# First layer's down weights issued in the mixing stage, small weights of all layers in the first norm

**Profile.** One profiled execution on the slowest core, in us unless ns is written; L12 is line 12 of the kernel. 1 busy time (PEld: TensorE's weight loads), 2 busy tenths in 40 slices (PEclk: granted clock), 3 DMA queues, 4 the chain that ended last, 5 costly groups with the idle time before them and its releaser, 6 DMA issues. The chain is left out here.

```text
span 1776.2 us, 29586 instructions
## 1 busy us (share of the span) xinstructions
PE 1304.4 (73%) x9162; PEld 710.9 (40%) x9162; DVE 1205.1 (68%) x2860; ACT 773.1 (44%) x1818; POOL 510.1 (29%) x431
## 2 busy tenths in 40 slices
PE   2357881398666556638758968759999999998997
PEld 2135650234522222412218822225555555555433
DVE  4677879442499999797754577677666666666433
ACT  0015551022433233238852378716666666666232
POOL 0545558130266666305640045610000000000000
PEclk9999995599899899868979988869999999999998
DMA  5252101103621220054224422111001010000100
GB/s 182 58 174 96 30 19 40 37 23 101 200 83 71 71 82 29 10 173 91 68 76 115 132 60 51 39 41 30 25 16 28 16 28 20 20 25 17 42 0 24
DMA packets 105244, 108.49 MB, mean 61 GB/s; under 512 B 16007, under 2 KB 85159, under 8 KB 104423
## 3 DMA queue, kind: packets, MB, share of 16 engines
q1 hardware_dynamic: 97991, 92.76, 17.1%
q0 software_dynamic: 7168, 14.69, 2.8%
HBM read 67.42 MB, written 31.59 MB: 56 GB/s over the span
## 5 line engine op out<-in xcount | busy, mean ns | idle before, releaser
L898 DVE TENSOR_REDUCE negmax<-ps 128x1 f32<-128x1024 f32 (+7 forms) x256 | 184.2, 750 | 64.3 <-PE ps L821 36.5
L864 ACT ACTIVATE probs<-ps,negmax 128x1024 f32<-128x1024 f32 (+7 forms) x256 | 187.7, 739 | 39.6 <-DVE negmax L898 39.2
L1966 ACT ACTIVATE probs<-masked,negmax 128x256 f32<-128x256 f32 (+1 forms) x256 | 143.9, 562 | 135.2 <-DVE negmax L2032 130.1
L1543 POOL TENSOR_TENSOR drive<-du,b_spread 128x1024 f32<-128x1024 f32 x64 | 150.4, 2354 | 144.5 <-DMA b_spread<-b_rows 77.3
L1493 PE MATMUL ps<-read,ident 128*128 128x512 f32 x256 | 127.8, 622 | 49.0 <-DVE read L1569 49.0
L821 PE MATMUL ps<-Q,K 128*128 128x512 bf16 (+3 forms) x384 | 119.3, 368 | 55.7 <-ACT probs L864 41.0
L1565 DVE TENSOR_TENSOR_SCAN state<-ps,drive 128x1024 f32<-128x1024 f32 x64 | 146.3, 2286 | 5.5 <-POOL drive L1543 5.5
L1894 PE MATMUL ps<-ident,probs 128*128 128x128 f32 x640 | 121.2, 287 | 31.0 <-ACT farT L1974 30.5
L1528 ACT ACTIVATE ps<-delta,A 128x1024 f32<-128x1024 f32 x64 | 71.6, 1118 | 164.0 <-DVE state L1565 164.0
L961 POOL MEMSET combT<- 128x2048 bf16 x1 | 1.8, 1805 | 457.2 <-POOLq L1774 457.2
L2032 DVE CUSTOM_DVE_ANT_0 masked<-ps,mask 128x256 f32<-128x256 f32 (+1 forms) x256 | 121.9, 476 | 1.1 <-PE ps L1881 1.1
(11 more groups left out here) (356 smaller groups left out, 2795.3 us busy)
## 6 DMA issues: line engine op xcount, KB each, us to landing
b_spread<-b_rows SPq DMA_DIRECT2D x32, 512.0 KB, 3.5
dispatch<-zero_rows SPq DMA_DIRECT2D x17, 512.0 KB, 7.7
xb<-dispatch SPq DMA_DIRECT2D x34, 256.0 KB, 3.2
results<-yo SPq DMA_DIRECT2D x34, 256.0 KB, 2.4
w<-in_L_w SPq DMA_DIRECT2D x32, 256.0 KB, 3.7
VR<-V SPq DMA_DIRECT2D x256, 32.0 KB, 1.9
qk_parts<-parts SPq DMA_DIRECT2D x8, 384.0 KB, 4.2
Q<-qk_parts SPq DMA_DIRECT2D x48, 64.0 KB
```

What stands on the lines that cost most here:

```text
L864: nc.scalar.activation(probs[:, u % PR, jt * P:T], src, ACT.Exp, bias=negmax[:, u % PR:u % PR + 1], accum_out=total[:, u % PR:u % PR + 1]) ...
L898: nc.vector.tensor_reduce(negmax[:, u % PR:u % PR + 1], src, AX.X, ALU.max, negate=True).then_inc(mx, 1)
L1543: nc.gpsimd.tensor_tensor(drive[:, n % 2, k, :], t.du[:, k, b * T:(b + 1) * T], bsp[:, n % RING, :], ALU.mult).then_inc(drived, 1)
L1966: nc.scalar.activation(probs[qt % 2][h][:, 0:m], masked[h][:, 0:m], ACT.Exp, bias=negmax[:, u:u + 1], scale=-1.0, accum_out=total[:, u:u + ...
```

**Starting point.**

- time, median of 3 runs: 1786.06 us (1785.15 to 1786.19)
- time of the profiled execution: 1778.03 us
- its span in the trace: 1776.2 us
- its mean granted TensorE clock: 0.918 of full speed
- busy: PE, DVE, ACT, POOL: 1304.4, 1205.1, 773.1, 510.1 us
- busy tenths of DVE in the first four of 40 slices (44.4 us each): 4, 6, 7, 7
- DMA busy tenths in these slices: 5, 2, 5, 2

**Computes.**

```python
x = L0_attn_x
xn = _layernorm(x, axis=-1)
x = x + _L0_attn_ref(xn, ...) + _L0_ffn_ref(xn, ...)   # mixing of 16 heads per token; 8 gated experts, top 2
xn = _layernorm(x, axis=-1)
x = x + _L1_attn_ref(xn, ...) + _L1_ffn_ref(xn, ...)   # state-space scan; switch experts, top 1
xn = _layernorm(x, axis=-1)
x = x + _L2_attn_ref(xn, ...) + _L2_ffn_ref(xn, ...)   # causal attention; 32 gated experts, top 4
xn = _layernorm(x, axis=-1)
x = x + _L3_attn_ref(xn, ...) + _L3_ffn_ref(xn, ...)   # dilated attention; 32 hashed experts, top 4
return x
```

```python
D, F, E, K = (128, 344, 8, 2)
logits = xt @ Ws + bs
topk_w, topk_idx = jax.lax.top_k(logits, K)
topk_w = jax.nn.softmax(topk_w, axis=-1)
...
h = jax.nn.silu(jnp.einsum('td,edf->tef', xt, Wg)) * jnp.einsum('td,edf->tef', xt, Wu)
y = jnp.einsum('tef,efd->ted', h, Wd)
```

**Patch.** Setup keeps only the loads of x and the identity. The other small loads are issued by SyncE in the first norm; those that the first layer reads still count on the old semaphore, eleven that only later layers read on a new one, which SyncE waits for in the mixing stage. The 43 pieces of the down weights are issued at the head of SyncE's stream in the mixing stage and no longer in routing. `A` is passed to each norm.

```diff
--- before.py
+++ after.py
@@ -102,25 +102,6 @@
         def _(sp):
             sp.dma_start(g.x[:], A["x"].rearrange("(i p) d -> p i d", p=P)).then_inc(loaded, 16)
             sp.dma_start(g.ident[:], A["ident"]).then_inc(loaded, 16)
-            sp.dma_start(g.wr[0][:], A["L0_wr"]).then_inc(g.const, 16)
-            sp.dma_start(g.br[0][:], A["L0_br"]).then_inc(g.const, 16)
-            sp.dma_start(g.iota[:], A["L2_iota"]).then_inc(g.const, 16)
-            sp.dma_start(g.token[:], A["L1_token"]).then_inc(g.const, 16)
-            sp.dma_start(g.tri[:], A["L1_tri"]).then_inc(g.const, 16)
-            sp.dma_start(g.ones[:], A["L1_ones"]).then_inc(g.const, 16)
-            for e in range(0, 32, ES):
-                sp.dma_start(g.restart[:, e:e + ES, :], A["L1_restart"]).then_inc(g.const, 16)
-            sp.dma_start(g.wr[1][:], A["L1_wr"]).then_inc(g.const, 16)
-            sp.dma_start(g.wscan[:], A["L1_wo"]).then_inc(g.const, 16)
-            sp.dma_start(g.wr[2][:], A["L2_wr"]).then_inc(g.const, 16)
-            sp.dma_start(g.br[2][:], A["L2_br"]).then_inc(g.const, 16)
-            sp.dma_start(g.wqk[:], A["L2_wqk"]).then_inc(g.const, 16)
-            sp.dma_start(g.bqk[:], A["L2_bqk"]).then_inc(g.const, 16)
-            sp.dma_start(g.wv[:], A["L2_wv"]).then_inc(g.const, 16)
-            sp.dma_start(g.bv[:], A["L2_bv"]).then_inc(g.const, 16)
-            sp.dma_start(g.wh[:], A["L3_wh"]).then_inc(g.const, 16)
-            sp.dma_start(g.wkeys[:], A["L3_wkeys"]).then_inc(g.const, 16)
-            sp.dma_start(g.scale[:], A["L3_scale"]).then_inc(g.const, 16)
             sp.wait_ge(loaded, 32)
 
         @block.vector
@@ -130,7 +111,7 @@
             dve.wait_ge(copied, 1)
 
 
-def residual_norm(nc, g, first, last):
+def residual_norm(nc, g, A, first, last):
 
     s = open_scope(nc, g)
     ps = g.ps
@@ -148,6 +129,29 @@
         xturned = s.sem("ln_xturned")
         xcopied = s.sem("ln_xcopied")
         block = s.ctx.enter_context(nc.Block())
+
+        @block.sync
+        def _(sp):
+            if first:
+                sp.dma_start(g.wr[0][:], A["L0_wr"]).then_inc(g.const, 16)
+                sp.dma_start(g.br[0][:], A["L0_br"]).then_inc(g.const, 16)
+                sp.dma_start(g.iota[:], A["L2_iota"]).then_inc(g.const, 16)
+                sp.dma_start(g.token[:], A["L1_token"]).then_inc(g.const, 16)
+                sp.dma_start(g.tri[:], A["L1_tri"]).then_inc(g.const, 16)
+                sp.dma_start(g.ones[:], A["L1_ones"]).then_inc(g.const, 16)
+                for e in range(0, 32, ES):
+                    sp.dma_start(g.restart[:, e:e + ES, :], A["L1_restart"]).then_inc(g.const, 16)
+                sp.dma_start(g.wr[1][:], A["L1_wr"]).then_inc(g.later, 16)
+                sp.dma_start(g.wscan[:], A["L1_wo"]).then_inc(g.later, 16)
+                sp.dma_start(g.wr[2][:], A["L2_wr"]).then_inc(g.later, 16)
+                sp.dma_start(g.br[2][:], A["L2_br"]).then_inc(g.later, 16)
+                sp.dma_start(g.wqk[:], A["L2_wqk"]).then_inc(g.later, 16)
+                sp.dma_start(g.bqk[:], A["L2_bqk"]).then_inc(g.later, 16)
+                sp.dma_start(g.wv[:], A["L2_wv"]).then_inc(g.later, 16)
+                sp.dma_start(g.bv[:], A["L2_bv"]).then_inc(g.later, 16)
+                sp.dma_start(g.wh[:], A["L3_wh"]).then_inc(g.later, 16)
+                sp.dma_start(g.wkeys[:], A["L3_wkeys"]).then_inc(g.later, 16)
+                sp.dma_start(g.scale[:], A["L3_scale"]).then_inc(g.later, 16)
 
         @block.tensor
         def _(pe):
@@ -2434,6 +2438,8 @@
 
         @block.sync
         def _(sp):
+            wloaded[2](sp)
+            sp.wait_ge(g.later, LATER_CONSTANTS)
             sp.wait_ge(mix.loaded, mix.all_loaded)
             sp.wait_ge(wloaded[0], 16 * wloaded[1])
             for half in range(2):
@@ -2790,6 +2796,7 @@
         g.bv = g.sb("bv", [P, P])
         g.maskb = g.sb("maskb", [P, P], BF16)
         g.const = g.sem("constants_loaded")
+        g.later = g.sem("later_constants_loaded")
         setup(nc, g, A)
         scratch = dict(scratch, b_rows=b_rows, dispatch0=dispatch0, results0=results0, dispatch2=dispatch2, results2=results2)
         early = open_scope(nc, g)
@@ -2798,17 +2805,18 @@
             g.scan = {n: early.sb(n, list(W[n].shape), BF16 if n == "seln" else F32) for n in SCAN_WEIGHTS}
             g.scan_loaded = early.sem("scan_weights_loaded")
             for n, layer in enumerate(layers[:2]):
-                residual_norm(nc, g, first=(n == 0), last=False)
+                residual_norm(nc, g, A, first=(n == 0), last=False)
                 LAYERS[layer](nc, g, A, scratch)
         clear_semaphores(nc, g.used)
         for layer in layers[2:]:
-            residual_norm(nc, g, first=False, last=False)
+            residual_norm(nc, g, A, first=False, last=False)
             LAYERS[layer](nc, g, A, scratch)
-        residual_norm(nc, g, first=False, last=True)
+        residual_norm(nc, g, A, first=False, last=True)
         finish(nc, g, out)
 
 
-CONSTANTS = 16 * (17 + 32 // ES)
+CONSTANTS = 16 * (6 + 32 // ES)
+LATER_CONSTANTS = 16 * 11
 SCAN_WEIGHTS = ("win", "convk", "convb", "wxdt", "wxbc", "wdt", "bdt", "alog", "seln", "D")
 BLOCKS0 = 40
 BLOCKS2 = 96
@@ -2849,11 +2857,13 @@
             mixing.load(sp)
             for k, name in enumerate(("wg", "wu")):
                 sp.dma_start(w[:, k], W[name].rearrange("p f n -> p (f n)")[:, 0:EXPERTS * HIDDEN]).then_inc(wloaded, 16)
+
+        def load_down_weights(sp):
             for e, j, at, row, m in pieces:
                 sp.dma_start(wd[at:at + m, j, e, :], W["wd"][row % P:row % P + m, row // P, :]).then_inc(wloaded, 16)
 
         route_to_slots(nc, g, 0, r, EXPERTS, TOP, BLOCKS0, dispatch, load_weights)
-        mix_and_experts(nc, g, r, mixing, w, wd, (wloaded, 2 + len(pieces)), HIDDEN, EXPERTS, BLOCKS0, dispatch, results,
+        mix_and_experts(nc, g, r, mixing, w, wd, (wloaded, 2 + len(pieces), load_down_weights), HIDDEN, EXPERTS, BLOCKS0, dispatch, results,
                         g.rows0_sent, g.rows0_back, back,
                         scratch["dispatch2"].rearrange("(p i) d -> p (i d)", p=P), weights(A, 1))
 
```

**After the run.** Faster: a run takes 1.4% less time than it did.

| | before | after |
|---|---|---|
| time, median | 1785.61 us (1782.75 to 1786.19, 4 runs) | 1758.51 us (1756.60 to 1764.49, 4 runs) |
| ratio | | 0.9858, 95% interval 0.9836 to 0.988 |
| span of the profiled execution | 1776.2 us | 1758.5 us |

By the ratio the kernel became 25.4 us faster (21.4 to 29.3: the ratio's distance from 1 times 1785.61). The two profiled executions lie only 17.7 us apart, though: the profiled execution of the kernel before, at 1778.03 us, was a fast one against its median.

The account below looks back on a forecast made before the run. The prediction took SyncE's issuing of loads to bound the setup and routing stages while compute engines had finished. Gains of 5.0 + 13.9 = 18.9 us took 1786.1 to 1767.2 us, range 1762 to 1772.

Parts of the forecast that it names:

- Setup: Setup stage: without SyncE's small loads it ends with the identity's cast, so the norm starts at 8.24, 5.0 us less.
- The moved issues: First norm stage: 21 small-load issues need about 9.9 us of its 11.6 us, staying hidden by less than 2 us.
- Routing: Routing stage: without the 43 down-weight issues, mixing begins some 0.6 us after VectorE's slots, 13.9 us less.
- The feared collision: Start of mixing: down-weight transfers crowd the indirect stores, 56 us become 75 or more, losing 19 us; no separate chance given.

**Why the prediction was right in direction and too small.**

**Main cause.** The kernel became faster because two early stages no longer wait for SyncE to finish issuing loads. The changed kernel's mixing stage starts at 35.7 us instead of 56.7 to 57.3 us in two traces of each, 21.2 us earlier on average, and its span ends 20.9 us earlier on average. Timed twice against the kernel before, it took 25.4 us less (21.4 to 29.3) and 21.1 us less (16.8 to 25.3).

**It is the issuing, not the data.** With the down weights moved as in the change and 43 loads of 128 bytes issued in their place in routing, SyncE was busy for 20.70 us, the mixing stage started at 53.2 us, and the kernel was only 4.1 us faster than before (1.1 to 7.0), against 21 to 25 us without those loads.

**Setup: right.** The forecast was 5.0 us from a norm that starts 0.5 us behind the cast of the identity. The norm started 4.9 us earlier, and with this move alone the kernel took 6.4 us less (3.6 to 9.1). The moved issues ended at 17.21 us, under the norm stage that lasts to 20.0, hidden as forecast. The margin was 2.8 us where the forecast had under 2, because it counted 21 issues (9.9 us) and there are 19 (8.9 us).

**Routing: the step that failed.** The forecast put the new start of the mixing stage 0.6 us behind the end of VectorE's slots and took that end, 42.1 us, from the one trace of the kernel before: a start at 42.7, so 13.9 us to gain. That row was not the usual one. In that execution the 32 weight loads of the routing logits took 332 ns on average; in the five traces of the changed kernel and its variants, and in a second trace of the unchanged one, only 10 to 14 of the 32 were that slow (most of the others took 192 ns), and the slots came 1.9 to 2.2 us sooner behind the start of the norm. In the kernel before this made no difference: its second trace had the slots done at 40.39 us instead of 42.11, and the mixing stage still began at 57.32, since SyncE issued until 56.67. Once the issues are gone, VectorE's chain sets the stage's end and the 2.0 us count. So the term was 15.8 to 16.5 us, not 13.9: with the down weights moved alone the mixing stage began at 40.82 us, 15.8 us earlier than in the first trace of before and 16.5 us earlier than in the second, and the kernel took 12.3 us less (8.7 to 15.9). The sum that the traces support is 5.0 + 16.2 = 21.2 us instead of 18.9.

**What the clock did.** In the trace of the changed kernel the granted clock was 1.00 (2.4 GHz) from 19 to 22 us and 0.50 (1.2 GHz) from 22.4 us, in the middle of the logits, which start at 20.04 us, behind TensorE's first work of all, the norm's transposes from 14.74 us on. In the first trace of the kernel before the clock was not recorded there, and the loads' pace of 333 ns stands for 0.50. That the kernel before shows both cases in two executions means that neither is the change's doing. The Trainium skill, "TensorE: Matmul & The Clock Gate", section "What's actually happening", says that the hardware's watch over TensorE does not restart with a kernel, so that the number of slow matmuls varies between runs of one kernel; the two traces of the unchanged kernel, with 32 slow weight loads and 14, agree with it.

**The feared collision: absent.** The rival was that the down weights' transfers would crowd the 32 indirect stores at the head of the mixing stage and give up to 19 us back. From the first store's start to the last one's end it was 53.7 us before and 53.7 us after, and the dispatched rows were asked for 55.9 us into the stage in both.

**The rest of the miss.** The forecast time of 1767.2 us and its lower end of 1762 us lay above the measured 1758.5 us. The mis-sized term explains 2.3 us of the 8.7: with 21.2 us in the place of 18.9 the forecast would have been 1764.9 us, inside its range. So the range was too narrow as well. It left some 5 us on either side, while the changed kernel ran between 1756.6 and 1769.6 us in 9 executions and the kernel before between 1777.9 and 1789.3 us in 19; the second timing of the changed kernel gave 1763.4 us.

The remainder is not seen in either of the two stages that the forecast was about. Two traces of the kernel before part by 9.4 us, nearly all of it between 731 and 1190 us, in the third layer, whose code the change does not touch. Two pieces of that scatter can be seen there. The third layer's routing logits, 32 weight loads like the first layer's, took 5.0 us in the first trace of the kernel before and 4.9 us in that of the changed kernel, but 6.9 us in the second trace of each, and the routing was 2.0 us longer there. And the attention behind this routing began 0.6 us after VectorE's last step in the first trace of the kernel before, 3.1 us after it in the second, and 4.7 to 4.8 us after it in both of the changed kernel. In the last three it began 0.55 us behind the landing of SyncE's last store of the attention's projected rows (`qk_parts`), which took 10.0 us from its issue in the second trace of the kernel before and 11.7 us in both of the changed one, against 7.3 us in the first trace of before. With the small loads moved this store took 11.2 to 12.5 us in four traces, without that 6.3 to 10.0 us in three; whether the change has a part in it was not tested. What makes up the rest of the scatter, and whether the true gain is nearer 21 or 25 us, stays open.

**What to carry to other kernels.**

A stage that closes with a barrier ends with the slowest stream, and a queue of loads that nobody in this stage reads is work on that stream: put such issues into a stage in which another engine is the last, and check from the timeline that they fit there. When the wait that ended last is taken away, the next one decides, so size the gain by that next chain in more than one execution; a chain with slack may look 2 us longer in one trace than in the others at no cost, until it is the one that counts. Judge a change of this size by timed ratios and by the place where the lead appears, not by the difference of two spans, which here ran from 14.6 to 27.2 us for the same pair of kernels.

**What the runs showed of the hardware.**

Issuing on SyncE cost 481 ns for each load of 128 bytes (20.70 us for 43) and 431 to 459 ns for each piece of the first layer's down weights, of 4 to 64 KB (18.55 to 19.75 us for 43): the smaller size made nothing cheaper. This is no fixed price of an issue: in the trace of the kernel before, `wq` took 1.21 us to issue, and the six pieces of the third layer's down weights 11.27 us. The Trainium skill, "DMA: Bandwidth & Descriptors", section "Issuing engines are not separate DMA queues", calls the sequencer's time to initiate a DMA "usually small relative to the DMA itself". For a single load the trace of the kernel before agrees, with 0.43 us on SyncE for a small load in setup against 1.6 to 3.7 us from its issue to its landing; but the sum of those small times was the critical path of two stages, and it went on holding one of them when there was next to no data to move.
